# Self attention: maxima from the second half's scores plus the relu of a difference; two-pair attention: projections two phases ahead

**Profiler page.** One profiled execution on the slowest core, in us unless ns is written; L12 is line 12 of the kernel. 1 busy time (PEld: TensorE's weight loads), 2 busy tenths in 40 slices (PEclk: granted clock), 3 DMA queues, 4 the chain that ended last, 5 costly groups with the idle time before them and its releaser, 6 DMA issues. The chain is left out here.

```text
span 3178.3 us, 41890 instructions
## 1 busy us (share of the span) xinstructions
PE 2899.5 (91%) x16085; PEld 1596.6 (50%) x16101; DVE 1625.7 (51%) x3316; ACT 1276.5 (40%) x1810; POOL 1285.3 (40%) x1026
## 2 busy tenths in 40 slices
PE   7999899999999999897998999968887899988898
PEld 3566444444444444343477898933333233322687
DVE  3635655555555564585651222255563777785400
ACT  4442544444444444364421111134333466565232
POOL 2241466665676666602252222215564210000443
PEclk9999999999999999998999999989998899999899
DMA  1410000000000000000035555420001000000476
GB/s 56 110 36 7 33 19 6 24 6 6 11 6 6 11 1 1 1 1 29 1 137 215 195 195 213 159 63 6 7 7 40 8 11 8 11 11 1 143 235 178
DMA packets 76857, 175.74 MB, mean 55 GB/s; under 512 B 19549, under 2 KB 54290, under 8 KB 63860
## 3 DMA queue, kind: packets, MB, share of 16 engines
q0 software_dynamic: 21744, 118.63, 10.8%
q1 hardware_dynamic: 54916, 54.43, 5.7%
HBM read 141.70 MB, written 27.64 MB: 53 GB/s over the span
## 5 line engine op out<-in xcount | busy, mean ns | idle before, releaser
L1661 POOL TENSOR_TENSOR l1x_added<-l1x_added,l1x_probs 128x1024 f32<-128x1024 f32 x224 | 527.6, 2355 | 164.3 <-ACT l1x_probs L1958 140.3
L1958 ACT ACTIVATE l1x_probs<-l1x_slots 128x1024 f32<-128x1024 f32 x256 | 262.1, 1024 | 321.9 <-PE l1x_slots L1785 320.9
L1158 DVE TENSOR_REDUCE l3a_halves<-l3a_ring 128x1 f32<-128x512 f32 x512 | 323.8, 683 | 88.4 <-PE l3a_ring L1000 84.5
L2085 DVE TENSOR_REDUCE l1x_tops<-l1x_ring 128x1 f32<-128x512 f32 x512 | 325.0, 684 | 47.9 <-PE l1x_ring L1741 47.7
L1117 ACT ACTIVATE l3a_probs<-l3a_slots 128x1024 f32<-128x1024 f32 x256 | 248.1, 1021 | 166.1 <-PE l3a_slots L1021 166.1
L1778 PE MATMUL l1x_slots<-l1x_Q,l1x_K 64*128 64x512 f32 x1152 | 301.7, 601 | 4.1 <-DVE l1x_acc L2134 1.8
L1800 PE MATMUL l1x_pv<-l1x_probs,l1x_V 128*64 128x512 f32 x1152 | 267.6, 598 | 0.0
L3752 DVE TENSOR_TENSOR l2f_hh<-l2f_sg,l2f_hid 128x256 f32<-128x256 f32 (+1 forms) x184 | 69.8, 380 | 217.3 <-ACT l2f_sg L3599 217.3
L952 POOL TENSOR_TENSOR l3a_OT<-l3a_raw,l3a_rsum 128x512 f32<-128x512 f32 x16 | 20.3, 1267 | 394.5 <-DVE l3a_rsum L1189 394.5
L3599 ACT ACTIVATE l2f_sg<-l2f_hid 128x256 f32<-128x256 f32 (+1 forms) x184 | 64.6, 352 | 280.1 <-PE l2f_hid L3515 277.8
L3515 PE MATMUL l2f_hid<-l2f_xgT,l2f_gate 128*128 128x256 f32 (+1 forms) x736 | 166.8, 349 | 2.3 <-ACT l2f_xgT L3586 1.5
(11 more groups left out here) (729 smaller groups left out, 5232.1 us busy)
## 6 DMA issues: line engine op xcount, KB each, us to landing
l1x_w<-in_l_qkv SPq DMA_DIRECT2D x16, 384.0 KB, 3.0
slots_in<-zeros SPq DMA_DIRECT2D x1, 4992.0 KB, 18.4
l2f_yg<-rows_out SPq DMA_DIRECT2D x8, 512.0 KB, 5.6
l2f_xg<-slots_in SPq DMA_DIRECT2D x15, 272.0 KB, 3.8
slots_in<-zeros SPq DMA_DIRECT2D x1, 2944.0 KB, 19.9
x<-in_x SPq DMA_DIRECT2D x4, 512.0 KB, 7.7
l1x_xn<-in_l_w SPq DMA_DIRECT2D x2, 1024.0 KB, 5.1
x<-x SPq DMA_DIRECT2D x4, 512.0 KB, 2.9
```

Of the source, the lines that this page charges most:

```text
L1158: nc.vector.tensor_reduce(halves[:, k % 2, col:col + 1], bank_of(banks[e]), AX.X, ALU.max).then_inc(s["bank_done"], 1)
L1661: ins = nc.gpsimd.tensor_tensor(added[h][:], added[h][:], probs[:, n % PROBS, :, :], ALU.add)
L1958: ins = nc.scalar.activation(p, s2[m % 2], ACT.Exp)
L2085: ins = nc.vector.tensor_reduce(tops[:, e * NT + t, h:h + 1], bank, AX.X, ALU.max)
```

**Timings so far.**

| | us |
|---|---|
| median of 3 runs | 3176.93 |
| the profiled execution | 3180.04 (span 3178.3) |
| PE, DVE, ACT busy in the whole span | 2899.5, 1625.7, 1276.5 |
| l3a, from the first to the last maxima matmul | 2449.3 to 2905.6 |
| l3a, 2475 to 2908: PE idle for VectorE's reductions, for the exponentials | 27.1, 12.0 |
| one projection of q or k in l3a: 4 matmuls, then the copy by ScalarE | 4 x 0.275, 0.278 |
| l3x, first to last value matmul | 2152.4 to 2413.7 |
| l1x, first to last value matmul | 366.2 to 1304.4 |

**Reference program.**

```python
# layer 3, cross attention: keys are x (1024) and the context (77)
q = ln @ W_q
kv = jnp.concatenate([xn @ W_kv, ln @ W_kv], axis=1)
qn = rmsnorm(q, q_gamma) * SCALE
kn = rmsnorm(k, k_gamma)
sim = jnp.where(full_mask, jnp.einsum('bhid,bhjd->bhij', qn, kn), neg)
out = jnp.einsum('bhij,bhjd->bhid', softmax(sim), v)
...
# layer 3, self attention
attn = jnp.einsum('bhnd,bhmd->bhnm', q, k) * (1.0 / np.sqrt(DK))
attn = jax.nn.softmax(attn, axis=-1)
y = jnp.einsum('bhnm,bhmd->bhnd', attn, v)
y = y.transpose(0, 2, 1, 3).reshape(b, n, d)
return y @ w_proj
```

**Patch.** In the self attention the keys' first half is replaced, for the maxima alone, by the difference of the halves, Kd = K[first] - K[second]. Since max(a, b) = b + relu(a - b), a step makes the difference scores ("apart", banks 4 and 5), ScalarE stores their relu in SBUF, then TensorE makes the second half's scores ("max", banks 6 and 4), and VectorE adds and takes the maximum in one pass per bank. There are 8 such steps per unit, one per key tile, and the maxima go straight to `W`. The copy of the value sums moves from ScalarE to VectorE. The turn moves behind the last tile's values, and the value event of a unit's last tile goes ahead of the next unit's first scores.

In `plan64` the five-group order goes, and both attentions take the order of `thirds`; with rms the projections of phase at + 2 (q, k, c) stand in the second half of phase at, and those of phase 1 ahead of the first scores. The context's values get three tiles of their own.

```diff
@@ plan_self
+    def apart(u, k):
+        nonlocal relus
+        events.append(("apart", (4, 5), (ring[4], ring[5]), relus, held[relus - 2] if relus > 1 else None, u, k))
+        relus += 1
+        ring[4] = ring[5] = ("relu", relus)
+        spare.clear()
+        spare.extend((5, 6))
+
+    def maxima(u, k):
+        nonlocal dves, tops
+        events.append(("max", (6, 4), (ring[6], ring[4]), tops, u, k))
+        ring[6], ring[4] = ("dve", dves + 1), ("dve", dves + 2)
+        dves, tops = dves + 2, tops + 1
+        held.append(dves)
...
-    paces = (3, 2, 2, 2, 3, 2, 2, 0)
...
         for i in range(NT):
+            if i == 0 and n:
+                events.append(("value", n - 1))
+                events.append(("sums", u - 1))
             events.append(("score", n, u, i))
-            todo = range(done, done + paces[i]) if u + 1 < units else range(0)
-            done += len(todo)
-            if i == NT - 1 and u + 1 < units:
-                turn(u + 1)
-            maxima(u + 1, todo[0:1])
+            if u + 1 < units:
+                maxima(u + 1, i)
             if u and i in (1, 2):
                 events.append(("part", i - 1, u - 1))
-            if n:
+            if i:
                 events.append(("value", n - 1))
-            if u and i == 0:
-                events.append(("sums", u - 1))
-            maxima(u + 1, todo[1:2])
             for e in jobs.get((u, i), ()):
                 job(*e)
...
-            maxima(u + 1, todo[2:])
+            if i + 1 < NT and u + 1 < units:
+                apart(u + 1, i + 1)
+            if i + 1 == NT and u + 2 < units:
+                apart(u + 2, 0)
+            if i + 1 == NT and u + 1 < units:
+                turn(u + 1)
@@ self16
+                if kind == "k" and h == 0:
+                    spread_done(pool, kind, g, 1)
+                    pool.tensor_tensor(Kd[g % 2][:], K[g % 2][:, 0:CH], K[g % 2][:, CH:S], ALU.subtract).then_inc(s["low_ready"], 1)
+                    return
...
+            def rise(n, held):
+                act.wait_ge(s["apart_psum"], n + 1)
+                if held is not None:
+                    act.wait_ge(s["bank_done"], held)
+                nc.scalar.activation(above[:, n % 2, :, :], ring[:, 0:2, :], ACT.Relu).then_inc(s["above_ready"], 1)
...
-            def maxima(banks, seen, k):
-                dve.wait_ge(s["max_psum"], seen)
+            def maxima(banks, n, u, k):
+                dve.wait_ge(s["above_ready"], n + 1)
+                dve.wait_ge(s["max_psum"], n + 1)
                 for e in range(2):
-                    col = k // 4 * 4 + 2 * (k // 2 % 2) + e
-                    nc.vector.tensor_reduce(halves[:, k % 2, col:col + 1], bank_of(banks[e]), AX.X, ALU.max).then_inc(s["bank_done"], 1)
+                    col = 32 * (2 * (k % 2) + e) + 16
+                    over = above[:, n % 2, e, :]
+                    nc.vector.tensor_tensor_reduce(over, bank_of(banks[e]), over, 1.0, -3e38, ALU.add, ALU.max,
+                                                   W[:, u % 2, k // 2, col:col + 1]).then_inc(s["bank_done"], 1)
@@ plan64
+        jobs(0, "qs", "ks", "cs")
         events.append(("root", None, 0))
-        job("v", 0)
+        jobs(0, "v")
         events.append(("low", None, 0))
-        busy(16)
...
+        jobs(1, "q", "k", "c")
...
     for at in range(phases):
         for h in range(2):
             last = (at, 0) if h else (at - 1, 1)
+            scores(at, h, 0)
+            if h == 0:
+                jobs(at + 1, *(("qs", "ks", "cs") if rms else ("q", "k")))
+            if last[0] >= 0:
+                values(*last, 2)
...
+            scores(at, h, 2)
+            if rms and h == 0 and at + 1 < phases:
+                events.append(("low", None, at + 1))
+                waiting += steps(at + 1, range(NT), (0, NT))
+            if rms and h:
+                jobs(at + 2, "q", "k")
+            values(at, h, 1)
+            turn()
+            if h == 0:
+                jobs(at + 1, "v")
...
+            if rms and h:
+                jobs(at + 2, "c")
+            if rms and not h:
+                maxima(2)
@@ cross64
-        V = [sb(f"V{i}", [P, KT, P]) for i in range(2)]
+        V = [sb(f"V{i}", [P, NT, P]) for i in range(2)]
+        Vc = [sb(f"Vc{i}", [P, P]) for i in range(3)]
```

More of the change, by code:

```diff
@@ L674, in plan_self, with take, job, out @@
     events = []
-    rings, slots = deque((4 + i, None) for i in range(3)), deque((i, None) for i in range(4))
-    acts = dves = 0
+    spare, slots = deque((5, 6)), deque((i, None) for i in range(4))
+    acts = dves = tops = relus = 0
+    held, ring = [], {4: None, 5: None, 6: None}
     def low(kind, g, h):
         events.append(("low", kind, g, h))
-    def job(kind, *at, pool=rings):
+    def take():
+        bank = spare.popleft()
+        spare.append(bank)
+        return bank, ring[bank]
+    def job(kind, *at, pool=None):
         nonlocal acts
-        bank, freed = pool.popleft()
+        bank, freed = pool.popleft() if pool else take()
         acts += 1
         events.append(("job", bank, freed, acts, kind, *at))
[L686 to L694, removed]
+        if pool is None:
+            ring[bank] = ("act", acts)
+        else:
+            pool.append((bank, ("act", acts)))
+    def apart(u, k):
[11 more added lines that the diff above has]
+        held.append(dves)
     def turn(u):
         nonlocal dves
-        bank, freed = rings.popleft()
-        events.append(("turn", bank, freed, dves, u))
+        events.append(("turn", 6, ring[6], dves, u))
         dves += 1
-        rings.append((bank, ("dve", dves)))
-    def out(b, t, pool=rings):
+        ring[6] = ("dve", dves)
+    def out(b, t):
         nonlocal dves
-        bank, freed = pool.popleft()
+        bank, freed = take()
         events.append(("out", bank, freed, dves, b, t))
         dves += 1
-        pool.append((bank, ("dve", dves)))
+        ring[bank] = ("dve", dves)
     events.append(("norm", 0))
@@ L721, in plan_self @@
     low("k", 0, 1)
-    order = [2 * s + h for h in range(2) for s in range(steps // 2)]
     pieces = [("v", 0, i, 1) for i in range(NT)] + [("q", 0, CH + i, 256) for i in (0, 256)]
[L724 to L727, removed]
+    for k in range(steps):
+        apart(0, k)
+        job(*pieces[k], pool=slots)
+        maxima(0, k)
+    for piece in pieces[steps:]:
+        job(*piece, pool=slots)
     low("q", 0, 1)
+    apart(1, 0)
     turn(0)
@@ L829, in self16 @@
         V = sb("V", [P, B, NT, 2 * D])
-        halves = sb("halves", [P, 2, 16])
+        Kd = [sb(f"Kd{i}", [P, CH], BF16) for i in range(2)]
+        above = sb("above", [P, 2, 2, CH])
         W = sb("W", [P, 2, 4, P])
@@ L851, in bank_free, with in_order @@
             if freed is not None:
-                eng.wait_ge(s["job_done" if freed[0] == "act" else "bank_done"], freed[1])
+                eng.wait_ge(s[{"act": "job_done", "dve": "bank_done", "relu": "above_ready"}[freed[0]]], freed[1])
+        def in_order(banks):
+            lo, hi = sorted(n - 4 for n in banks)
+            return ring[:, lo:hi + 1:hi - lo, :], int(banks[0] > banks[1])
         @block.sync
@@ L991, in project_values, with maxima, turn @@
                 last.then_inc(s["job_psum"], 1)
-            def maxima(banks, u, k):
+            def maxima(banks, u, k, keys):
                 b, g, h = parts_of(u)
-                pe.wait_ge(s["low_ready"], max(low_at["q", g, h], low_at["k", g, k % 2]))
-                at, keys = h * CH + k // 4 * P, slice(k % 2 * CH, k % 2 * CH + CH)
+                pe.wait_ge(s["low_ready"], max(low_at["q", g, h], low_at["k", g, 0], low_at["k", g, 1]))
+                at = h * CH + k // 2 * P
                 for e in range(2):
-                    j = 2 * (k // 2 % 2) + e
+                    j = 2 * (k % 2) + e
                     rows = slice(32 * j, 32 * j + 32)
[L1000 to L1004, removed]
+                    last = nc.tensor.matmul(bank_of(banks[e]), Qb[g % 2][rows, at:at + P], keys[g % 2][rows, -CH:], start=True, stop=True, tile_position=(32 * j, 0))
+                return last
+            def turn(out, u, dves):
+                pe.wait_ge(s["bank_done"], dves)
                 for t in range(4):
@@ L1061, in _ @@
                         bank_free(pe, freed)
-                    maxima(e[1], *e[4:])
+                    maxima(e[1], *e[4:], Kb).then_inc(s["max_psum"], 1)
+                elif e[0] == "apart":
+                    for freed in e[2]:
+                        bank_free(pe, freed)
+                    maxima(e[1], *e[5:], Kd).then_inc(s["apart_psum"], 1)
                 elif e[0] == "turn":
                     bank_free(pe, e[2])
-                    turn(bank_of(e[1]), e[4])
+                    turn(bank_of(e[1]), e[4], e[3])
                 elif e[0] == "score":
@@ L1212, in _, with plan64 @@
                     add_out(bank_of(e[1]), e[3], outs, *e[4:])
```

(102 more changed lines are left out.)

119 lines of the change are left out of this document (26 added, 93 removed).

**Outcome.** Slower: a run takes 2.3% more time than it did.

The changed kernel takes 3252.16 us (median of 4 runs, 3247.16 to 3256.47) against 3179.33 us of the kernel before on the same chip: a ratio of 1.023, interval 1.0216 to 1.0245. That is 73 us more, slower as forecast; the time lies in the stated range, and the loss is nearly twice the 40 us of the sum.

The account below looks back on a forecast made before the run. The self attention was taken as bound by a 3.5 us loop per tile through scores, direct maxima, VectorE's passes and difference matmuls. 3176.9 + 60 (self attention) - 20 (two-pair attention) = 3217 us, range 3165 to 3260.

Parts of the forecast that it names:

- the 40 us of the sum: Whole kernel: 60 us lost in the self attention, 20 gained in the two-pair attention, 3176.9 to 3217 us.
- The longer loop per tile: Self attention, key tile: scores 1.14, direct maxima 0.39, two passes 1.31, difference matmuls 0.39, handovers 0.3: 3.5 us.
- the last tile of a unit: Self attention: the turn and the values come ahead of the next scores, making this tile 5.2 us.
- a unit without projections: Self attention: seven tiles of 3.5 us and a last one of 5.2 us, 29.7 us.
- the 15 units: Self attention: 446 us plus 56 for projections and other jobs, about 500 us, 65 more than before.
- fit beside the next scores: Self attention, each tile: ScalarE's added relu of 1024 columns, about 1 us, runs beside the next scores.
- The projections now delay the difference matmuls by their copy: Self attention: 48 projections each delay the difference matmuls by an estimated 0.65 us, 31 us together.
- 56 us forecast for jobs: Self attention's 15 units: 31 us for projections' copies and some 25 for values, transposes and outputs.
- The opening costs 5 us more: Start of the self attention: the first maxima, now strictly in turn, cost 5 us more.
- The discount of 10 us on the self attention: Self attention: its losses of 65 and 5 us were discounted to 60 for overlaps missed.
- The two-pair attention gives 20 us: Two-pair attention: projecting two phases ahead takes copies and roots out of TensorE's way, saving 20 of 260 us.
- The way to faster: Passes hide under values, tiles stay 3.2 us, stalls go (15 us), two-pair gives 25: 3137 us; faster by over 0.2%: 0.17.

**Why the direction was right and the loss only half forecast.**

The kernel got 2.3% slower (3179.33 to 3252.16 us), and the main cause is that the new maxima step of the self attention is one chain through a single PSUM bank, bank 4: difference matmuls, ScalarE's relu, direct maxima matmuls, VectorE's two passes, and only then the next difference matmuls, each waiting for bank 4. It takes 3.46 us a key tile, longer than the 3.20 us at which scores and exponentials alternate anyway; 15 units went from 435.5 to 498.1 us. Letting the relu free bank 4 half way, with more work for ScalarE, took 38.0 of those 62.6 us back and brought the kernel from 1.023 to 1.0127 times the time before, which is 33 of the 73 us; making VectorE's first pass free it took 24.4 back in the units; with the old self attention and the rest of the change the kernel took 3166.79 us against 3174.23, so the two-pair attention has no part in the loss. The other large part is the opening of the self attention, 22.8 us longer and 5.0 us later.

- **The longer loop per tile, 3.5 us.** Its length came out (3.46), and so, nearly, did the last tile of a unit (5.2 forecast, 4.76 measured), a unit without projections (29.7 forecast, 29.0 to 29.5 measured) and the 15 units (500 forecast, 498.1). But the loop I named was not the one that binds. I ran it through the scores (1.14) and let the relu "fit beside the next scores". The scores are over by then; the direct maxima wait for the relu to leave bank 4, and 0.43 + 1.02 + 0.10 = 1.55 us by that way happens to be nearly the 0.39 + 1.14 that I had put down for the difference matmuls and the scores. With a relu of 0.28 us the tile fell to 3.19 us, and there the forecast loop takes about 2.9 us, not 3.5: the difference matmuls and the next scores start within 0.1 us of each other where I had put 0.39 ahead of the scores, and from the scores through both passes to the next difference matmuls it is 2.86 us, handovers included, where I had 1.14 + 0.39 + 1.31 = 2.84 and 0.3 for handovers on top. So the right 3.5 was luck: a loop of 2.9 us, counted too long, stood in for a chain of 3.46 that I had not seen. This is the step that failed as a mechanism.
- **The projections now delay the difference matmuls by their copy.** Right: such a tile takes 3.99 us, 0.53 more than a quiet one (0.65 forecast), and 3.50 with the projections moved behind and bank 4 freed first, where freeing bank 4 first alone gave 3.95. Of 56 us forecast for jobs the eleven units show about 60 (381.4 less 11 quiet units of 29.2).
- **The opening costs 5 us more.** This is the term that was mis-sized: it cost 22.8, and another 5.0 ahead of it. I counted a chain of 3.4 us a step at the full clock. In the trace TensorE's granted clock is 0.50 (1.2 GHz) throughout the steps, where it was 1.00 before: it fell while TensorE waited 6.43 us for the keys' difference and did not rise again in steps that leave it idle 11 of 38 us. A step takes 4.67 us; eight at 3.46 would take 27.7 instead of 37.4, so the clock accounts for an estimated 10 us. No run tried the opening with the wait filled, so that share is read from the traces alone. The relu is not what binds there: the direct maxima stand behind a value tile's matmuls (2.08 us at that clock), and with the short relu and with the relu in two instructions the opening took 46.5 us as well. A further 5.7 us is the wait for the second half of the queries, projected behind the value tiles and now wanted before the first turn: with them in front the opening took 40.7 us instead of 46.4. I had not followed that dependence. The 5.0 us ahead of it (38.1 us from the last value matmul of the two-pair attention to the first maxima matmul, against 33.1 with the old self attention behind the same two-pair attention) are that wait for both halves of the keys, 6.43 us where it was 1.07.
- **The discount of 10 us on the self attention "for overlaps that I miss".** None showed; the terms as summed (70) were already too low beside the 88 us that the two traces show from the end of the two-pair attention to the last lifted queries.
- **The two-pair attention gives 20 us.** Its value matmuls span 240.1 us instead of 261.3, so the size is right where it arises; alone it was worth 7.4 us by the medians, 8.6 by the ratio (0.9973, 0.9963 to 0.9983), less than half of the forecast. Where the rest went stays open: the wait for the last stage's gather took 33.9 to 38.7 us in the seven traces with the new two-pair order and 32.8 in the one trace before, and it differs by about 5 us between kernels that are alike there.
- **The way to faster** (passes hidden under the values, 3.2 us a tile) is not what this order does, but nearly what it does once bank 4 is freed in time: tiles of 3.18 to 3.21 us in all four runs that freed it earlier. Even then the kernel was 1.2 to 1.6% slower than before.

What is still over in those better orders, 460.1 against 435.5 us in the units, lies mostly in the eleven units with projections (351.4 against 329.7). Part of it is the unit's end: the last four units take 108.6 us against 105.8, though their other tiles are at 3.18 to 3.21 us, as the tile of 4.76 us at the end has stayed; 0.7 us a unit would be some 10 of the 24.6 us, an estimate. The old place of the turn and of the last values was not tried in the new order. Splitting the relu and moving the projections together was not tried. So halving VectorE's passes could gain little: in the units before, TensorE waited for VectorE's reductions only 27.1 us in all, and its work moved to ScalarE and, through the banks, into TensorE's order.

**What to carry to other kernels.**

When a step is spread over more engines, follow each buffer around its whole cycle, writer, reader, next writer, and sum that cycle beside the loop that sets the pace today; a reader that "has time" still holds the buffer. An engine's first free bank should be the one that is wanted first: one swapped pair of banks was worth 24 us of 498 here. A sum that comes out right does not show that the right loop was summed: shorten one link and see whether the time follows. Check a new order in the opening too, where nothing else fills TensorE and its clock can stay low.

**What the runs showed of the hardware.**

- A combined pass of VectorE (add, maximum, 512 columns, one operand in PSUM) takes 0.69 us, the plain reduction 0.68; its result comes through a second instruction of 0.08 us, which the next pass overlaps.
- One relu of 1024 columns takes 1.02 us, two of 512 back to back 1.08 together, and 128 columns 0.28. The Trainium skill, "PSUM — Partial Sum Buffer", in its section "PSUM bank collisions raise a hardware error", asks that PSUM be guarded by semaphores per bank and quadrant, in the simple version per bank, and not per address. The split relu keeps to that, one instruction and one semaphore count a bank, and no run here tried anything finer.
- With TensorE busy 26.92 of 38 us in pieces of 0.6 and 2.1 us, the granted clock stayed at 0.50 for the whole 38 us after one wait of 6.43; packed (13.70 of 14 us, after a wait of 1.06) it was at 1.00. The busy share itself is swollen by the low clock: at 1.00 the same matmuls take 0.39 us in place of 0.60 and 1.13 in place of 2.08.
- A wait for ScalarE can stand as "issue" in the list of waits (51.4 us ahead of the maxima matmuls in the changed kernel): they start 0.10 us after ScalarE's relu, or its copy of a projection, ends in the timeline, and with the two banks swapped the profile names ScalarE's relu (0.60 us).
